# Attention mask decoded tile by tile, its first comparison on VectorE, and the last tile's right part biased and stored first

**Trace summary.** The page is one execution under the profiler, slowest core; times in us unless marked ns, Lnnn a source line. Parts: engine busy times, 40 slices in busy tenths (PEclk is TensorE's granted clock), DMA queues, the critical chain, the costliest instruction groups (busy, mean ns, idle before and its releaser), DMA issues.

```text
span 613.5 us, 9472 instructions
## 1 busy us (share of the span) xinstructions
PE 584.6 (95%) x3486; PEld 543.0 (88%) x3486; DVE 404.5 (66%) x754; ACT 271.2 (44%) x452; POOL 224.9 (37%) x256
## 2 busy tenths in 40 slices
PE   3999999999999969999999999999979999999995
PEld 3999999999999958778999999888779999888885
DVE  6999986766776737998887644432786332525454
ACT  5422244333353427999335644422354333424211
POOL 6957888876359994666101000000020000000013
PEclk9999999999999998999999999999999999999999
DMA  9997575679995645002347344544152344553002
GB/s 238 291 337 144 106 139 119 124 178 233 242 201 137 106 77 104 2 1 35 74 107 164 103 112 154 173 127 136 37 103 75 109 125 138 158 177 113 1 22 81
DMA packets 109228, 78.24 MB, mean 128 GB/s; under 512 B 46713, under 2 KB 101860, under 8 KB 109184
## 3 DMA queue, kind: packets, MB, share of 16 engines
q1 hardware_dynamic: 95872, 62.21, 37.9%
q0 software_dynamic: 13104, 15.42, 13.8%
q10 hardware_dynamic: 208, 0.03, 0.0%
HBM read 70.68 MB, written 6.96 MB: 127 GB/s over the span
## 4 chain that ended last, share of the span: by engine, by line
PE 48%; DMA 16%; POOL 16%; DVE 8%; issue 6%; ACT 4%; SPq 1%; POOLq 0%; DVEq 0%; ACTq 0%
PE ps L1294 14%; PE ps L1296 14%; PE ps L1295 14%; DMA cells<-rows,place 8%; POOL cells L487 4%; DMA cells_own<-cells 3%; POOL tmp L523 3%; DMA tmp<-cells 3%; POOL cells L439 2%; DMA cells<-d_act 2%; ACT b_hi L710 2%; DVE b_lo L1008 2%; POOL tmp L524 1%; PE ps L1543 1%; PE ps L1558 1%
## 5 line engine op out<-in xcount | busy, mean ns | idle before, releaser
L1294 PE MATMUL ps<-a_hi,ring_hi 128*128 128x384 f32 (+1 forms) x352 | 118.6, 337 | 0.9 <-DVE a_lo L924 0.5
L1296 PE MATMUL ps<-a_lo,ring_hi 128*128 128x384 f32 (+1 forms) x352 | 117.8, 335 | 0.0
L1295 PE MATMUL ps<-a_hi,ring_lo 128*128 128x384 f32 (+1 forms) x352 | 117.8, 335 | 0.0
L875 DVE TENSOR_TENSOR ring_lo<-raw,ring_hi 128x1024 fp32r<-128x1024 f32 (+2 forms) x56 | 67.3, 1219 | 54.6 <-ACT ring_hi L585 54.4
L487 POOL DMA_INDIRECT cells<-rows,place x48 | 74.5, 1552 | 23.9 <-issue 11.3
L585 ACT ACTIVATE ring_hi<-raw 128x1024 fp32r<-128x1024 f32 (+2 forms) x56 | 57.5, 1047 | 57.7 <-PE ps L1296 57.7
L868 DVE STREAM_TRANSPOSE ps<-raw 128x1024 f32<-128x1024 f32 x56 | 70.0, 1251 | 1.1 <-DMA raw<-in_L_gnn_wq_dram 0.9
L877 DVE TENSOR_TENSOR ring_lo<-ps,ring_hi 128x1024 fp32r<-128x1024 f32 x56 | 67.4, 1205 | 4.4 <-ACT ring_hi L590 4.2
L1294 PEld LDWEIGHTS ps<-a_hi,ring_hi 128*128 128x128 f32 (+1 forms) x352 | 65.9, 187 | 1.6 <-DVE ring_lo L877 0.7
L1295 PE MATMUL ps<-ring_hi,d_act 128*128 128x512 f32 (+2 forms) x172 | 66.2, 385 | 0.0
L1295 PEld LDWEIGHTS ps<-a_hi,ring_lo 128*128 128x128 f32 (+1 forms) x352 | 65.9, 187 | 0.1
(11 more groups left out here) (245 smaller groups left out, 1284.8 us busy)
## 6 DMA issues: line engine op xcount, KB each, us to landing
raw<-in_L_gnn_W_dram SPq DMA_DIRECT2D x22, 512.0 KB, 3.7
raw<-in_L_gnn_W_self_dram SPq DMA_DIRECT2D x16, 512.0 KB, 4.4
raw<-in_L_gnn_W_neigh_dram SPq DMA_DIRECT2D x16, 512.0 KB, 4.0
cells<-d_act POOLq DMA_DIRECT2D x24, 192.0 KB, 7.5
raw<-in_L_gnn_wq_dram SPq DMA_DIRECT2D x32, 128.0 KB, 5.7
raw<-in_L_gnn_wiq_dram SPq DMA_DIRECT2D x32, 128.0 KB, 7.4
raw<-in_L_gnn_wk_dram SPq DMA_DIRECT2D x32, 128.0 KB, 2.8
raw<-in_L_gnn_wik_dram SPq DMA_DIRECT2D x32, 128.0 KB, 2.9
```

Source lines behind the costliest of these rows:

```text
L875: eng.tensor_tensor(d, r, as32(h), ALU.subtract).then_inc(w_lo, 1)
L1294: eng.matmul(out_, l[0], r[0], start=first, stop=False)
L1295: eng.matmul(out_, l[1], r[0], start=False, stop=False)
L1296: return eng.matmul(out_, l[0], r[1], start=False, stop=last)
```

**Timings so far.**

| | before |
|---|---|
| time, median of 3 (lowest to highest) | 609.64 us (609.46 to 610.67) |
| profiled execution: its time, its span | 615.38 us, 613.5 us |
| mean granted TensorE clock | 0.993 |
| busy: PE, DVE, ACT, POOL | 584.6, 404.5, 271.2, 224.9 us |

**Task.**

```python
def _build_mask(edge_index, edge_type, edge_type_weights, dtype):
    src, dst = (edge_index[0], edge_index[1])
    w = jax.nn.softplus(edge_type_weights)
    mask = jnp.full((N, N), -jnp.inf, dtype=dtype)
    mask = mask.at[src, dst].set(w[edge_type - 1])
    diag = jnp.diagonal(mask)
    idx = jnp.arange(N)
    mask = mask.at[idx, idx].set(jnp.where(jnp.isneginf(diag), w[3], diag))
    return mask
...
scores = jnp.einsum('hnd,hmd->hnm', q2, k2) * scale + mask[None]
attn = jax.nn.softmax(scores, axis=-1)
...
W = jnp.zeros((OUTDIM, INDIM)).at[row, col].add(nnz_weight)      # last layer
return x @ W.T + bias
```

**Modification.** The reads of the third tile's tables are issued between pieces of GpSimd's arithmetic, where before they stood ahead of all of it. The softplus values of the types are finished earlier. The comparison with type 0, one of the four, moves to VectorE, right behind its stripping of the codes, into a buffer of its own for each tile. GpSimd then does three comparisons a tile. In the last layer the third tile's right part gets its bias before its left part, as soon as the tile's variance is known, and is stored ahead of the second tile's left part.

```diff
-        mask_tmp = [tmp[:, 2 * CELL * N:2 * CELL * N + N], tmp[:, 2 * CELL * N + N:2 * CELL * N + 2 * N],
-                    cells_own[:, CELL * N:CELL * N + N]]
+        kind_0 = [tmp[:, 2 * CELL * N:2 * CELL * N + N], cells_own[:, CELL * N:CELL * N + N], row_isd[:, :]]
+        mask_tmp = tmp[:, 2 * CELL * N + N:2 * CELL * N + 2 * N]
...
             def store_right(t):
-                eng.wait_ge(xb_ready, 2 * t + 2)
+                eng.wait_ge(xb_ready, 2 * t + 2 if t < NT - 1 else 2 * t + 1)
...
             store_left(0)
+            store_right(2)
             store_left(1)
-            store_right(2)
             store_left(2)
...
-            for tiles in ((0, 1), (2,)):
-                for c in range(CHAINS):
-                    eng.wait_ge(added[c], 16 * (G // CHAINS))
-                    for t in tiles:
...
+            def read_table(c, t):
+                eng.wait_ge(added[c], 16 * (G // CHAINS))
+                if c:
+                    eng.wait_ge(cells_read[t], 16 * STRIPS * c)
+                for m in strips:
+                    if c:
+                        eng.dma_start(cells_in[t][:, m], tables[c][t][:, m],
+                                      accum_op=ALU.add).then_inc(cells_read[t], 16)
+                    else:
+                        eng.dma_start(cells_in[t][:, m], tables[c][t][:, m]).then_inc(cells_read[t], 16)
+
+            for c in range(CHAINS):
+                read_table(c, 0)
+                read_table(c, 1)
+            read_table(0, 2)
+
+            eng.wait_ge(soft_step, 3)
+            link(eng.tensor_tensor(sp[:, 3, :], sp[:, 3, :], sp[:, 2, :], ALU.add))
+            eng.tensor_scalar(sp[:, 3, :], sp[:, 3, :], 1.0 / SCALE, None, ALU.mult).then_inc(sp_up, 1)
 
             eng.wait_ge(ids_flat, 1)
             for t in range(NT):
                 away = mask[:, t, :]
                 link(eng.tensor_scalar(away, iota[:, :], -float(t * P), part[:, 0:1], ALU.add, ALU.is_equal))
                 link(eng.tensor_scalar(away, away, -1.0, -FAR, ALU.add, ALU.mult))
-
-            eng.wait_ge(soft_step, 3)
-            link(eng.tensor_tensor(sp[:, 3, :], sp[:, 3, :], sp[:, 2, :], ALU.add))
-            link(eng.tensor_scalar(sp[:, 3, :], sp[:, 3, :], 1.0 / SCALE, None, ALU.mult))
+            read_table(1, 2)
 
             for t in range(NT):
-                eng.wait_ge(cells_read[t], 16 * STRIPS * CHAINS)
                 cell = cells_in[t].rearrange("p (m a) -> p m a", a=CELL)
-                away, (t2, t3) = mask[:, t, :], mask_tmp[:2]
+                away, t2, t3 = mask[:, t, :], kind_0[t], mask_tmp
                 eng.wait_ge(kind_up, t + 1)
                 kind = cell[:, :, 0].bitcast(I32)
-                link(eng.tensor_scalar(t2, kind, 0.0, sp[:, 3, ETYPES - 1:ETYPES], ALU.is_equal, ALU.mult))
                 for c in range(1, ETYPES):
                     link(eng.tensor_scalar(t3, kind, float(c << 23), sp[:, 3, c - 1:c], ALU.is_equal, ALU.mult))
                     link(eng.tensor_tensor(t2, t2, t3, ALU.add))
+                    if t == 0 and c == 1:
+                        read_table(2, 2)
...
-            for t in range(NT):
-                wait_normed(eng, 3, t if t < NT - 1 else NT)
+            for t in range(NT - 1):
+                wait_normed(eng, 3, t)
                 for c in (slice(0, N), slice(N, F)):
                     eng.tensor_tensor(x_sb[:, t, c], x_sb[:, t, c], brow[:, c], ALU.add).then_inc(xb_ready, 1)
+            t, left, right = NT - 1, slice(0, N), slice(N, F)
+            eng.wait_ge(var_up, 4 * NT)
+            eng.tensor_tensor(x_sb[:, t, right], x_sb[:, t, right], brow[:, right], ALU.add).then_inc(xb_ready, 1)
+            wait_normed(eng, 3, NT)
+            eng.tensor_tensor(x_sb[:, t, left], x_sb[:, t, left], brow[:, left], ALU.add).then_inc(xb_ready, 1)
...
             def kinds(t):
                 eng.wait_ge(cells_read[t], 16 * STRIPS * CHAINS)
                 kind = cells_in[t].rearrange("p (m a) -> p m a", a=CELL)[:, :, 0].bitcast(I32)
-                eng.tensor_scalar(kind, kind, (ETYPES - 1) << 23, None, ALU.bitwise_and).then_inc(kind_up, 1)
+                link(eng.tensor_scalar(kind, kind, (ETYPES - 1) << 23, None, ALU.bitwise_and))
+                eng.wait_ge(sp_up, 1)
+                eng.tensor_scalar(kind_0[t], kind, 0.0, sp[:, 3, ETYPES - 1:ETYPES], ALU.is_equal,
+                                  ALU.mult).then_inc(kind_up, 1)
...
             def last_add(t):
-                eng.wait_ge(xb_ready, 2 * t + 1)
+                eng.wait_ge(xb_ready, 2 * t + 1 if t < NT - 1 else 2 * t + 2)
```

More of the change, by code:

```diff
@@ L250, in gnn_stack @@
         cells_read = [sem(f"cells_read{t}") for t in range(NT)]
+        sp_up = sem("sp_up")
         kind_up = sem("kind_up")
```

**Estimate beforehand.** Around the mask GpSimd was taken to bound the kernel; 609.6 less TensorE's 5.6 us idle and 2.5 us slow clock gave 601.5 us (0.2 off for a ScalarE wait, 0.2 added for stores), range 600.0 to 604.0.

**After the run.** Change in run time: -0.66%.

| | before | after |
|---|---|---|
| time, median of 15 (lowest to highest) | 613.17 us (609.46 to 614.70) | 608.36 us (606.91 to 609.10) |
| ratio after to before, 95% interval | | 0.9934 (0.9915 to 0.9953) |
| profiled execution: its time, its span | 615.38 us, 613.5 us | 607.90 us, 606.1 us |

The change makes the kernel faster by 0.66% by the ratio, about 4 us (2.9 to 5.2 by its interval); the two medians lie 4.8 us apart. The time before, over 15 executions, is not the 609.64 us of the first three: the kernel before spreads over 5 us and the changed one over 2 us. The two profiled spans differ by 7.4 us, more than either.

What follows compares the result with a forecast made beforehand.

Steps and rivals of the forecast that it cites:

- The mechanism: Around the mask: GpSimd fills its 9.9 and 6.6 us gaps, mask whole at about 213, 7 us to spare.
- The price: TensorE's side around the mask: the idle 5.6 us goes, plus 2.5 us from the slow clock.
- about 4.5: TensorE's 7.0 us at granted clock 0.58, behind its idle time, should take about 4.5 us at full clock.
- the sum: Whole kernel: 609.6 less 5.6 idle and 2.5 slow clock gives 601.5 us; later heads simply shift.
- The added work on VectorE and the moved reads: VectorE's extra two fifths of a microsecond per tile fit into its waits; stripping tile 2 at 191 holds up nothing.
- The ending: Last layer's stores: 0.2 us gained, as the last left store still waits for the last addition.
- The rival: Third tile's last table lands some 12 us later, VectorE stands at its stripping, kernel takes 611 us; slower: 0.06.

Runs made afterwards that it cites:

- the other version with this ending: Whole change, with each of the nine comparisons left on GpSimd done twice into the same buffer: 615.92 us, ratio to the kernel before 1.0068.

**Why the prediction was wrong.**

The main cause of the outcome: the change takes GpSimd's decoding of the mask off the path, so that VectorE and TensorE no longer stand for the mask. What that gives is the delay that an execution had, and it differs from one execution to the next. The profiled execution before took 615.4 us and held 8.3 us of it. A second profile of the unchanged kernel took 610.8 us and held 3.0 us: from TensorE's first block of scores to the last one before it transposes the probabilities (the stretch, below) it took 12.09 us, where 9.1 is the floor, what it takes when nothing waits for the mask. With the whole change and each of GpSimd's comparisons done twice, so that the mask is whole 16.7 us later, VectorE again waited 8.5 us and the kernel took 615.9 us. The measured gain is 0.66%, about 4 us, and not the 8 us forecast.

- **The mechanism was right.** GpSimd was said to fill its waits for the third tile's tables, the mask to be whole at about 213 us, at 12.6 us a tile, and to stop mattering with 7 us to spare. Measured: 213.5 us, 12.6 us a tile, 8.3 us to spare.
- **The price was right for the execution that it was read from.** The forecast was 5.6 us of TensorE's idle time plus 2.5 us of slow clock, 8.1 us. The stretch shrank from 17.33 to 9.07 us, by 8.26: the block of scores before the last begins 5.69 us sooner after the first, its twelve score matmuls take 1.32 us and not 2.29, and the projection behind them 2.99 us and not 4.59. So 2.57 us came from the clock. The forecast's "about 4.5" us for this part at the full clock was given without its working (7.0 us at 0.58 would be 4.1); the part took 4.31.
- **The step that failed is the sum, "609.6 - 5.6 - 2.5 = 601.5".** It subtracts the delay of an execution of 615.4 us from a median of 609.64, which belongs to executions with less of it. The profile's own excess of 5.7 us over that median was on the page and was not used. Taken from its own execution, the sum is 615.4 - 8.1 = 607.3 us; the changed kernel's profiled execution took 607.9, and its 15 executions 606.9 to 609.1. With GpSimd relieved of 8.9 us of work in the kernel before, and nothing else touched, the time was 608.8 us: this is the floor that TensorE sets, and 601.5 lies below it.
- **The time before was itself poorly known.** Three executions at 609.5 to 610.7 us looked tight. Fifteen had a median of 613.17 us, and 31 more 611.38, from 608.6 to 615.5. Without the delay the spread shrinks to 2 or 3 us. Of the 6.9 us between 601.5 and the measured 608.4, 3.5 are the time before and 3.3 the gain (8.1 forecast, 4.8 between the medians). A better time before alone would not have saved the sum: 613.2 - 8.1 is 605.1, below every execution of the changed kernel.
- **The added work on VectorE and the moved reads cost nothing, as forecast.** With the change to the mask alone and the old ending, and with the kernel before relieved of GpSimd work, the stretch took 9.09 and 9.08 us. No part of the gain was lost later: everything behind it took 376.66 to 376.70 us in the four profiled executions with the old ending. The changed kernel's later start of 1.31 us was there before anything that the change moves.
- **The ending was undersized.** 0.2 us was allowed for the stores; the part behind the last block of scores fell by 0.4 to 0.6 us in the two executions that had the new ending.
- **The rival did not happen.** The fear was that the third tile's last table would land some 12 us later and hold VectorE. Its read was issued at 175.7 us, 0.4 later than before, and VectorE's stripping and its new comparison for that tile ran at 192.3 to 193.4 us, directly behind its own work.

What stays open is why GpSimd's chain is earlier in one execution than in another. The last scatter of edges starts at 127.88 us in one profile of the unchanged kernel and at 130.46 in the other, and this was not taken apart. The scatter is not all of it: with less work for GpSimd it starts at 128.93, yet decoding begins at 182.16, sooner than the 182.91 of the execution with 127.88. How much delay the median execution holds is not measured either. By the 4.8 us between the two medians it is somewhat over half of the 8.3 us, and by the 2.6 us between the 31 executions and the floor about a third. That it is a part and not all rests on two profiles of the unchanged kernel and on the clock of the 31: the 17 fastest have a mean granted clock of at least 0.997, the other 14 of at most 0.995.

**What to carry to other kernels.**

Before subtracting a wait from a time, compare the profiled execution's own time with the timed median. If the profile is slower, ask whether the wait to be removed is where the excess lies; if two independent chains meet there, their lateness varies, and the sum must start from the profiled execution, or go to the floor that the other chain sets. A small spread over three executions does not show that the kernel has none.

**What the runs showed of the hardware.**

A wait that varies by 3 us changed the time by almost 5. In the unchanged kernel's two profiles VectorE waited 8.4 and 5.3 us for the mask, the time was 615.4 and 610.8 us, and from TensorE's first block of scores to the last one before it transposes the probabilities it took 17.33 and 12.09 us. The excess goes with TensorE's clock: after it had been idle for 5.6 us the granted clock was 0.58 over the next 7.0 us, and twelve score matmuls took 2.29 us and not 1.32. With the whole change and GpSimd made late it was idle for 5.7 us, and the clock was 0.67 over the next 6.1 us. After an idle 2.5 us it stayed at 1.00. The Trainium skill, "TensorE: Matmul & The Clock Gate", Part 1, says that an idle array is put to 1.2 GHz, half of its full clock, and gets 2.4 GHz back once busy. The trace agrees: in the profile with 0.58, matmuls of 256 columns started 0.21 us apart at first and 0.12 us apart later in the same projection.

In the new ending VectorE's normalising of the last tile (two instructions) runs beside GpSimd's addition. Both engines' timelines, after:

```profile
597.10 1.49 DVE L1294 TENSOR_SCALAR tmp<-x_sb,mv,rstd 128x128 f32<-128x128 f32 x2
...
601.05 0.56 DVE L1278 TENSOR_TENSOR x_sb<-ps,x_sb 128x384 f32<-128x384 f32 x1 [0.77 <-PE ps L1732]
...
596.62 1.56 POOL L581 TENSOR_TENSOR x_sb<-x_sb,mask 128x640 f32<-128x640 f32 x1 [2.16 <-DVE mv L895]
```

Before, the same pair took 0.67 us, with GpSimd idle until it was nearly done:

```profile
603.85 0.67 DVE L1281 TENSOR_SCALAR tmp<-x_sb,mv,rstd 128x128 f32<-128x128 f32 x2
...
607.60 0.56 DVE L1265 TENSOR_TENSOR x_sb<-ps,x_sb 128x384 f32<-128x384 f32 x1 [0.81 <-PE ps L1719]
```

After, it takes 1.49 us, and 1.49 again in the other version with this ending. The last addition on VectorE starts 371.16 us behind the last block of scores (371.00 in that other version), where it was 370.76 to 370.81 in the four executions with the old ending. So 0.40 us of the new ending's gain is lost by then, and the stores give back 0.85, since the span ends 4.49 us behind that addition and not 5.34. That the longer pair is what costs the 0.40 was not shown. The Trainium skill, "SBUF — State Buffer", section "SBUF: two separate sides", says that VectorE, in some modes, and GpSimd share a pair of ports that one instruction holds to its end while the other stands. The trace agrees with that: GpSimd's addition starts at 596.62 and ends at 598.18; the first of VectorE's two instructions starts behind it, at 597.10, and takes 1.165 us, so that it ends at 598.27, just behind GpSimd's. The second takes 0.400 us, against 0.345 and 0.405 for the two before. That the ports are the cause was not tested here.
